# Recommendation tower on one core: a second layer in three rounded products, a one-hot ring of halves, compares in halves, and an earlier first build

## What was changed

- Layer 2 (`layer2`, `tile_layer2`): W_top2 and the first layer's output are split into rounded high and low parts (`w2_hi`, `w2_lo`, `h1`, `h1_lo`), and each fp32 matmul becomes three matmuls of fp32r. ScalarE makes the high parts; VectorE makes the low parts, in `low_w2` once and in `low_h1` and `tile_low_h1` for each half of the outputs.
- The bias of layer 1 is a 127th row of the weights of chunk 0, against ones in `zT_hi`; so ScalarE does one ReLU for two units where it did two.
- Layer 3 works in PSUM in place; `next_layer1` waits for its end (`y_ready`) rather than for the bias sum (`h2_ready`).
- The one-hot ring has three halves of four chunks where it had two whole builds of eight chunks; TensorE uses a half with the high and the low table and then gives it back. Compares of superblocks after the first are of 128 columns where they were of 256.
- At the start the first build comes before the first split, and the high part of table 0 is copied through PSUM as that of the others is.

```diff
             def lookup_part(s, k, n):
+
                 g = max(x for x in range(NL) if AT[x] <= k)
-                j = k - AT[g]
-                half, c0 = n // 2, n % 2 * (CH // 2)
+                j, half = k - AT[g], n // 2
+                m = (s * NO + k) * 2 + half
                 first = s == 0
...
-                table = (table_hi, table_lo)[half]
-                for c in range(c0, c0 + CH // 2):
-                    last = pe.matmul(lookp[g % 2][:, j * SB:(j + 1) * SB], table[:, k, c, :], onehot[:, k % HOTS, c, :],
-                                     start=(half == 0 and c == 0), stop=(half == 1 and c == CH - 1))
-                if n == 3:
+                if n % 2 == 0:
+                    pe.wait_ge(onehot_built, m + 1)
+                if n == 0 and j == 0 and not (first and g < 2):
+                    pe.wait_ge(lookup_drained, s * NL + g - 1)
+                if first and half == 0:
+                    pe.wait_ge((hi_ready, lo_ready)[n % 2], k + 1)
+                table = (table_hi, table_lo)[n % 2]
+                for c in range(CH // 2):
+                    last = pe.matmul(lookp[g % 2][:, j * SB:(j + 1) * SB], table[:, k, half * CH // 2 + c, :],
+                                     onehot[:, m % HOTS, c, :], start=(n == 0 and c == 0),
+                                     stop=(n == 3 and c == CH // 2 - 1))
+                if n % 2 == 1:
                     last.then_inc(looked_up, 1)
...
             def first_lookup(k):
-                if k + 1 < NO:
+                if 0 < k < NO - 1:
                     copy_high(k + 1)
                 for n in range(4):
+                    if k == 0 and n == 1:
+                        copy_high(1)
                     lookup_part(0, k, n)
...
             def layer2(u, t, half):
 
+                if u + t + half == 0:
+                    pe.wait_ge(w2_hi_ready, 2)
+                    pe.wait_ge(w2_lo_ready, 1)
+                if t == 0:
+                    pe.wait_ge(h1_lo_ready, u * 2 + half + 1)
                 for c in (2 * half, 2 * half + 1):
-                    if t == 0 and c % 2 == 0:
-
-                        pe.wait_ge(h1_ready, u * 2 + c // 2 + 1)
-                    last = pe.matmul(mlpp[:, 0, t * N2:(t + 1) * N2], h1[:, c, t * P:(t + 1) * P], w2_sb[:, c, :],
-                                     start=(c == 0), stop=(c == N1 // P - 1))
+                    for h, w in ((h1, w2_hi), (h1, w2_lo), (h1_lo, w2_hi)):
+                        last = pe.matmul(mlpp[:, 0, t * N2:(t + 1) * N2], h[:, c, t * P:(t + 1) * P], w[:, c, :],
+                                         start=(c == 0 and w is w2_hi and h is h1), stop=(c == N1 // P - 1 and h is h1_lo))
...
             def relu1(u, half):
                 act.wait_ge(h1_filled, u * 2 + half + 1)
-                for n in (2 * half, 2 * half + 1):
-                    last = act.activation(h1[:, n, :], mlpp[:, half, n % 2 * SB:(n % 2 + 1) * SB],
-                                          ACT.Relu, bias=b1_sb[:, n:n + 1])
-                last.then_inc(h1_ready, 1)
+                act.activation(h1[:, 2 * half:2 * half + 2, :], mlpp[:, half, :].rearrange("p (n k) -> p n k", n=2),
+                               ACT.Relu).then_inc(h1_ready, 1)
...
-                if k >= HOTS:
-                    dve.wait_ge(looked_up, s * NO + k - HOTS + 1)
-                elif k == 0 and s > 0:
-                    dve.wait_ge(looked_up, s * NO)
-                for c in range(CH):
-                    last = dve.tensor_scalar(onehot[:, k % HOTS, c, :], ids_all[0:RP, g, j, :],
-                                             float(c), None, ALU.is_equal)
...
+                for half in range(2):
+                    m = (s * NO + k) * 2 + half
+                    if m >= HOTS:
+                        dve.wait_ge(looked_up, m - HOTS + 1)
+                    for c in range(CH // 2):
+                        for at in [slice(0, SB)] if s == 0 else [slice(0, P), slice(P, SB)]:
+                            last = dve.tensor_scalar(onehot[:, m % HOTS, c, at], ids_all[0:RP, g, j, at],
+                                                     float(half * CH // 2 + c), None, ALU.is_equal)
+                    last.then_inc(onehot_built, 1)
+                    dve.wait_ge(onehot_built, m + 1)
...
+            def low_h1(u, half):
+                dve.wait_ge(h1_ready, u * 2 + half + 1)
+                at = slice(2 * half, 2 * half + 2)
+                dve.scalar_tensor_tensor(h1_lo[:, at, :], mlpp[:, half, :].rearrange("p (n k) -> p n k", n=2), 0.0,
+                                         h1[:, at, :], ALU.max, ALU.subtract).then_inc(h1_lo_ready, 1)
...
                 build(s + 1, 0)
                 build(s + 1, 1)
+                if mlp:
+                    low_h1(s - 1, 0)
+                    low_h1(s - 1, 1)
                 build(s + 1, 2)
...
-            dve.wait_ge(ids_transposed, 1)
-            zero_pads(0)
-            for k in range(NO):
-                split(k)
-                build(0, k)
+            build(0, 0)
+            split(0)
+            zero_pads(1)
+            for k in range(1, NO):
+                split(k)
+                build(0, k)
+            dve.wait_ge(ids_transposed, 1)
+            zero_pads(0)
             superblock(0)
```

More of the change, by code:

```diff
@@ L47, in dlrm_tower, with z_rows @@
     QUADS = P // 4
+    def z_rows(c):
+        return slice(0, ZK + (c == 0))
+    ONES = slice(ZK // 32 * 32, ZK + 1)
+    assert ZK < P
     LOOKUPS = [[5, 16], [1, 2], [7, 8], [10, 11]]
@@ L84, in dlrm_tower @@
     AT = [sum(len(x) for x in LOOKUPS[:g]) for g in range(NL)]
-    HOTS = 2
+    HOTS = 3
     HALF = NO // 2
@@ L164, in dlrm_tower @@
         grams, gramsT = gram_sb[:, 0], gram_sb[:, 1]
[L165 to L170, removed]
+        zT_hi = sb("zT_hi", [ZK + 1, ZC, SB], f32r)
+        zT_lo = sb("zT_lo", [ZK + 1, ZC, SB], f32r)
+        h1 = sb("h1", [P, N1 // P, SB], f32r)
+        h1_lo = sb("h1_lo", [P, N1 // P, SB], f32r)
+        w2_hi = sb("w2_hi", [P, N1 // P, N2], f32r)
+        w2_lo = sb("w2_lo", [P, N1 // P, N2], f32r)
+        stage = sb("stage", [P, N1 // P, N2], fp32)
+        head = sb("head", [P, 2, N2], fp32)
+        w3_rows, b2_rows = head[:, 0], head[:, 1]
+        w1z_stage = [stage[:, 0:2, :], stage[:, 2:4, :], head[:, :, :]]
+        w1z_raw = [w1z_stage[c][z_rows(c)].rearrange("p a b -> p (a b)") for c in range(ZC)]
+        w2_raw = stage[:, :, :]
         y = sb("y", [P, TILES], fp32)
@@ L182, in dlrm_tower @@
         assert len(table_raw) == NO and DENSE_SLOT * D >= ROWS_PLACES * CH * D
-        w1z_hi = sb("w1z_hi", [ZK, ZC, N1], f32r)
-        w1z_lo = sb("w1z_lo", [ZK, ZC, N1], f32r)
+        w1z_hi = sb("w1z_hi", [ZK + 1, ZC, N1], f32r)
+        w1z_lo = sb("w1z_lo", [ZK + 1, ZC, N1], f32r)
         w1d = sb("w1d", [P, N1], fp32)
[L186 to L189, removed]
         ids_dram = nc.dram_tensor("ids_dram", (SUPER * NT, SB), fp16, kind="Internal").ap()
@@ L216, in dlrm_tower @@
         weights_loaded = sem("weights_loaded")
+        w2_loaded = sem("w2_loaded")
+        head_loaded = sem("head_loaded")
+        w2_hi_ready = sem("w2_hi_ready")
+        w2_lo_ready = sem("w2_lo_ready")
+        ones_made = sem("ones_made")
         rows_gathered = [[sem(f"rows_gathered{i}_{part}") for part in range(len(PARTS))] for i in range(2)]
@@ L250, in dlrm_tower @@
         h1_ready = sem("h1_ready")
+        h1_lo_ready = sem("h1_lo_ready")
         h2_filled = sem("h2_filled")
@@ L268, in dlrm_tower @@
         tile_h1_ready = sem("tile_h1_ready")
+        tile_h1_lo_ready = sem("tile_h1_lo_ready")
         tile_h2_filled = sem("tile_h2_filled")
@@ L287, in tile_unit, with tile_half @@
             return tile_h1p[t][n // 2][:, n % 2 * P:(n % 2 + 1) * P]
+        def tile_half(t, half):
+            return tile_h1p[t][half][:, 0:2 * P].rearrange("p (n k) -> p n k", n=2)
         def wait_filled(eng, s, name):
@@ L328, in spread_ids @@
             def spread_ids(u, half):
-                sp.wait_ge(onehot_built, (u - 1) * NO + (half + 1) * HALF)
+                sp.wait_ge(onehot_built, ((u - 1) * NO + (half + 1) * HALF) * 2)
                 row = ids_dram[u * NT + half * HALF:u * NT + (half + 1) * HALF, :]
@@ L374, in _ @@
                     load_dense(t, s * 2 + t)
+                    if s == 1 and t == 1:
+                        sp.wait_ge(w1z_lo_ready, ZC)
+                        sp.dma_start(w2_raw, w2.rearrange("(c p) n -> p c n", p=P)).then_inc(w2_loaded, 16)
+                        sp.dma_start(w3_rows, bass.AP(w3.tensor, w3.offset, [[0, P], [1, N2]])).then_inc(head_loaded, 16)
+                        sp.dma_start(b2_rows, bass.AP(b2.tensor, b2.offset, [[0, P], [1, N2]])).then_inc(head_loaded, 16)
                     for batch in itertools.islice(batches, BATCHES[2 * (s - 1) + t]):
@@ L382, in _ @@
             sp.wait_ge(out_stored, 16)
-        WEIGHTS = 5 * 16
+        WEIGHTS = 16
         @block.gpsimd
@@ L460, in copy_high @@
```

(104 more changed lines are left out.)

58 lines of the change are left out of this document (17 added, 41 removed).

## The computation

```python
e = stack([tbl_f[ids[:, f]] for f in range(26)], axis=1)      # B=2048, 26 x 128, fp32
combined = concatenate([e, dense_x[:, None, :]], axis=1)       # B, 27, 128
interact = einsum('bfd,bgd->bfg', combined, combined)
z = interact[:, triu_i, triu_j]                                # 351 pairs, k=1
h = concatenate([z, dense_x], axis=1)                          # 479 columns
h = maximum(h @ W_top1 + b_top1, 0.0)                          # W_top1 479 x 512
h = maximum(h @ W_top2 + b_top2, 0.0)                          # W_top2 512 x 256
y = h @ W_top3                                                 # W_top3 256 x 1
```

## Where the time went without the edit

| what | value |
|---|---|
| time, median of 3 runs | 391.81 us (391.31 to 392.46) |
| the profiled execution's own time | 390.72 us |
| its span in the profile | 388.6 us |
| ScalarE busy | 241.0 us (62%) |
| GpSimd busy | 275.8 us (71%) |
| 283 indirect gathers on GpSimd, mean of one | 972 ns |
| TensorE's granted clock, mean | 0.996 |

### One profiled run, no edit

The page is one execution under the profiler, slowest core; times in us unless marked ns, Lnnn a source line. Parts: engine busy times, 40 slices in busy tenths (PEclk is TensorE's granted clock), DMA queues, the critical chain, the costliest instruction groups (busy, mean ns, idle before and its releaser), DMA issues. The chain is left out here.

```text
span 388.6 us, 9370 instructions
## 1 busy us (share of the span) xinstructions
PE 364.7 (94%) x2924; PEld 348.1 (90%) x2924; DVE 211.0 (54%) x792; ACT 241.0 (62%) x713; POOL 275.8 (71%) x290
## 2 busy tenths in 40 slices
PE   3988989799999999999998999989999998999987
PEld 1978979699899999999897999979999997999885
DVE  7897566614756456453666346463564543840344
ACT  5546678545766676665765566656667666567562
POOL 5777777777777777777777777777777777777400
PEclk9999999989999999999999999999999999999999
DMA  8954612222131322213213132122314214111100
GB/s 228 264 147 110 179 55 84 57 74 71 51 89 52 89 57 63 76 51 67 79 51 91 55 83 58 57 84 55 86 55 89 57 51 94 56 48 57 41 2 1
DMA packets 23434, 30.24 MB, mean 78 GB/s; under 512 B 12722, under 2 KB 16378, under 8 KB 23385
## 3 DMA queue, kind: packets, MB, share of 16 engines
q0 software_dynamic: 9056, 18.56, 18.6%
q1 hardware_dynamic: 14329, 11.09, 10.3%
HBM read 29.59 MB, written 0.05 MB: 76 GB/s over the span
## 5 line engine op out<-in xcount | busy, mean ns | idle before, releaser
L403 POOL DMA_INDIRECT rows<-in_tbl,gather_ids x283 | 275.0, 972 | 88.6 <-issue 86.0
L731 ACT ACTIVATE gram_sb<-gramp 27x104 f32<-27x104 f32 x488 | 121.6, 249 | 72.5 <-PE gramp L523 67.3
L908 DVE TENSOR_SCALAR onehot<-ids_all 125x256 fp32r<-125x256 f16 x512 | 130.2, 315 | 62.9 <-PE lookp L453 58.4
L523 PE MATMUL gramp<-features 128*123 128x104 f32 x992 | 122.7, 269 | 3.3 <-ACT features L731 1.8
L523 PEld LDWEIGHTS gramp<-features 128*123 128x123 f32 x992 | 116.3, 187 | 5.4 <-issue 5.1
L453 PE MATMUL lookp<-onehot,table_hi 125*128 125x256 f32 x512 | 78.9, 295 | 2.7 <-DVE onehot L908 2.7
L453 PE MATMUL lookp<-onehot,table_lo 125*128 125x256 f32 x512 | 75.6, 291 | 0.0
L453 PEld LDWEIGHTS lookp<-onehot,table_hi 125*128 125x128 f32 x512 | 66.9, 193 | 5.8 <-DVE onehot L908 5.1
L453 PEld LDWEIGHTS lookp<-onehot,table_lo 125*128 125x128 f32 x512 | 66.0, 192 | 0.0
L919 DVE STREAM_TRANSPOSE gram_sb<-gram_sb 128x832 f32<-128x832 f32 (+2 forms) x18 | 17.1, 948 | 61.7 <-issue 44.0
L731 ACT ACTIVATE features<-fillp 128x512 f32<-128x512 f32 (+1 forms) x64 | 34.7, 547 | 8.7 <-PE fillp L494 8.2
(11 more groups left out here) (86 smaller groups left out, 247.8 us busy)
## 6 DMA issues: line engine op xcount, KB each, us to landing
rows_by_row<-in_tbl SPq DMA_DIRECT2D x640, 0.5 KB
rows<-in_tbl,gather_ids POOLq DMA_INDIRECT x283, 2.5
ids_all<-ids_dram SPq DMA_DIRECT2D x8, 250.0 KB
features<-in_tbl SPq DMA_DIRECT2D x4, 448.0 KB
ids_all<-ids_dram SPq DMA_DIRECT2D x12, 125.0 KB
rows<-in_r_dense_x SPq DMA_DIRECT2D x16, 64.0 KB, 4.2
rows<-in_tbl SPq DMA_DIRECT2D x2, 448.0 KB
w_sb<-in_W_top SPq DMA_DIRECT2D x1, 512.0 KB, 5.0
```

Source lines behind the costliest of these rows:

```text
L403: pool.indirect_dma_start(rows[:, t, SLOTS.index(f), :], None, tables[f], bass.IndirectOffsetOnAxis(ap=gather_ids[:, s * 2 + t, f:f + 1], ...
L523: last = pe.matmul(bank[0:GW, q * 4 * GC:(q + 1) * 4 * GC], quad.rearrange("d j f -> d (j f)")[:, 0:GW], quad[:, :, 0:GC], start=True, sto ...
L731: return act.activation(o, i, ACT.Copy)
L908: last = dve.tensor_scalar(onehot[:, k % HOTS, c, :], ids_all[0:RP, g, j, :], float(c), None, ALU.is_equal)
```

## Timing with the edit

Change in run time: +1.0%.

The changed kernel takes 395.31 us (median of 6 runs, 394.42 to 396.64) where the kernel before took 391.11 us (389.39 to 392.46): ratio 1.0105, 95% interval 1.0067 to 1.0143. It is slower by 1.05%, about 4.2 us. The profiled execution took 395.72 us, its span is 393.6 us, and TensorE's mean granted clock is 0.978 (before 0.996).

The account below looks back on a forecast made before the run. The prediction took TensorE as the bound: 391.8 + 13.9 (second layer) + 2.0 (tail) + 0.8 (low parts, later bank release) - 3.3 (gather waits) - 0.5 (start) = 404.7 us, range 401.5 to 408.

Parts of the forecast that it names:

- Second layer: Layer 2 on TensorE: twelve matmuls for each group of four, 0.50 us more per group, 28 groups, +13.9 us.
- Tail: Last two tiles: sixteen second-layer matmuls replaced by three each, +2.0 us; new low parts and later bank release, perhaps +0.8 us.
- Gather waits: TensorE's waits for gathers: the longest, 2.1 and 0.7 us near 75 us, stay; the other 3.3 us go as TensorE arrives later.
- the way to the other side: Earlier build and shorter compares let GpSimd through sooner, removing some 16 us of TensorE's idle time: near 391 us; faster 4%.
- Start: At the start VectorE sets the pace with unchanged total work; making build 0 earlier saves about 0.5 us.
- The ring and the compares: One-hots: the ring of three halves should hold; VectorE, 54% busy, gets about 1.4 us more per block and shorter compares.

## Review

### Why the prediction was wrong

The prediction was 404.7 us, slower by 12.9 us; measured was 395.31 us, slower by 4.2 us. The direction was right by luck: the large term, the second layer, was not there, and the cause that did make the kernel slower was missing from the sum.

**Main cause of the measured outcome.** The change moved the loads of W_top2, W_top3 and b_top2 into SyncE's almost unbroken queue of single-row loads, behind a wait of 2.6 us. The queue ran 3.3 us later to its end, and it is this queue that issues the ids from which VectorE makes the one-hots. The ids of the last superblocks came late, and TensorE, which had been 5.4 us ahead of the old kernel, waited 2.3 and 4.8 us for one-hots and ran at half clock for about 6 us behind each wait. With only those three loads issued by ScalarE the kernel took 0.9944 of the kernel before (390.88 us against 393.03 us beside it), where the whole change took 1.0105; the first wait was gone and the second, now 5.9 us, ended 2.6 us earlier. That second wait is thus the queue's own, and the moved loads set its end. With 128 of the 640 row loads taken out, and none ahead of the last ids, the kernel took 0.9809 (385.96 us), and in its profiled execution the waits for one-hots were 0.5 us.

**Second layer, +13.9 us forecast.** The step that failed was the count: the prediction took "four of them take 0.87 us, or 217 ns each" for four matmuls of the program and put twelve in their place. Those four records are two matmuls, and six took their place: the trace had 112 records where the loops call 56 matmuls in seven superblocks. One fp32 matmul of 256 columns is two records and 0.434 us; three of rounded parts, 0.117 us apart, are 0.35 us. Measured in the changed kernel with 128 row loads out, one part of the second layer (two matmuls of the program) takes 1.15 us with three products and 1.30 us with fp32, from the transposes ahead of it to those behind it: by estimate 4.2 us less over the 28 parts, where 13.9 more was forecast. The times of these two kernels, 385.96 and 386.53 us, cannot be told apart. The Trainium skill, "FP8 and Floating Point Precision", section "TensorE Precision Notes", says that true fp32 takes four passes through the array. The trace agrees: 0.434 us for 256 columns at 2.4 GHz is 4.1 clocks a column (434 x 2.4 / 256), and 0.117 us is 1.1.

**Tail, +2.0 and +0.8 us forecast.** The 2.0 us are the same miscount: the sixteen records were eight matmuls, and 24 took their place. From the start of the last superblock's first layer to the end it is 41.5 us before and 41.0 us after, so the 0.8 us for the low parts and the later release of the bank do not show either; no run measures them by themselves.

**Gather waits, -3.3 us forecast.** They fell by 4.1 us (6.1 to 2.0), but not because TensorE came later: it came earlier. The two waits near 75 us that the forecast kept are gone, and one of 2.0 us stands at 119 us. The gathers are faster, 953 against 972 ns each, and the last is issued at 359 us where it was at 364 us. In the kernel before, gathers between 36 and 340 us took 0.99 us in the mean where a run of compares of 256 columns covered at least four fifths of them, and 0.945 us where it covered less than one fifth. Single ones beside such compares took from 0.94 us (at 88.94 us) to 1.03 us (at 259.50 us). In the changed kernel the same two means are 0.949 and 0.943 us. With wide compares put back into the changed kernel with 128 row loads out, the mean of all gathers rose from 953 to 964 ns and the time from 385.96 to 387.74 us (0.9809 to 0.9897 of the kernel before). That this sets the whole difference of the times is likely and not proved, as the intervals overlap. Faster gathers had been named as the way to the other side, with 4% for a faster kernel.

**Start, -0.5 us forecast.** The first gram of the loop starts at 37.49 us where it was at 36.64 us: 0.85 us later. Copying table 0 through PSUM, which the prediction left out, holds the first split until 10.33 us. VectorE stands idle for 1.01 us ahead of the first build, for the ids from ScalarE, and for 0.57 and 0.69 us ahead of the first two splits, 2.3 us in all against 1.5 us before, and a clearing of padding (0.59 us) now stands between the splits. Its last build ends at 35.43 us where it ended at 34.10 us.

**The ring and the compares, forecast to be harmless.** That held. VectorE's busy share rose from 54% to 64%, and TensorE waited 0.5 us for one-hots in the trace in which the ids came in time. The prediction asked whether VectorE could keep up and did not ask what VectorE waits for. The trace of before had the sign: a wait of 6.06 us of VectorE at 327.79 us for the ids.

### What to carry to other kernels

Count the calls in the loops and hold them against the records in the profile before pricing a matmul by its record: an fp32 matmul left two records here, and three rounded products cost less than it. An engine that only issues DMAs, as SyncE here from 44 to 325 us, can be the one that decides without a line in the table of busy times; put its timeline beside the others, and place a new load where that queue is not the one that decides. Time gained ahead of such a queue is not kept: TensorE's 5.4 us of lead turned into a longer wait, and TensorE ran at 1.2 GHz for some 6 us behind it.

### What was not expected of the hardware

- The issue of one small DMA of 512 bytes by SyncE took 0.39 us; 640 of them are 250 us, nearly two thirds of the kernel. The Trainium skill, "DMA: Bandwidth & Descriptors", section "Issuing engines are not separate DMA queues", says that a second issuing engine saves only the sequencer's time for starting the DMA, usually small beside the DMA. Here the sequencer's time is what counts, and with it the wait that a load brings along: three loads with 1.3 us of issues and a wait of 2.6 us, moved from SyncE to ScalarE, took the ratio from 1.0105 to 0.9944.
- Idle stretches of TensorE of 2.0 us (up to 119.4 us), 2.3 us and 4.8 us were each followed by 1.2 GHz in the changed kernel: the granted clock was 0.50 from 121 to 124 us, from 261 to 267 us and from 333 to 339 us. One of 1.6 us in the kernel before (up to 256.5 us) and one of 1.8 us in the changed kernel with 128 row loads out (up to 119.9 us) were not: the clock stood at 1.00 behind them.
- The mean issue of a gather on GpSimd depends on the width of VectorE's compares beside it: with 128 row loads out the changed kernel has 953 ns with compares of 128 columns and 964 ns with those of 256 (953 and 972 ns in the changed kernel and the kernel before). The Trainium skill, "GPSIMD Engine Reference", section "Key points", says that GpSimd shares its SBUF interfaces with VectorE, with contention where a VectorE instruction is in a 2-port mode or has two SBUF inputs. The traces agree that the one slows the other; the compare has one tensor as input, and no run here shows in which mode it ran or which interface it held.
